# Last expert layer: one accumulating write a pass, other engines for some low parts and for the index cast, the table in pieces, the shared expert's halves summed in PSUM

**Profiler page.** How to read it: one execution, slowest core, us unless ns; L and a number is a source line. 1 busy time by engine, 2 the same in 40 slices (tenths; PEclk the granted TensorE clock), 3 DMA queues, 4 the chain that set the end, 5 groups by cost and what they waited for, 6 DMA issues and landing times.

```text
span 2499.1 us, 66229 instructions
## 1 busy us (share of the span) xinstructions
PE 2159.9 (86%) x27363; PEld 1777.4 (71%) x27363; DVE 1525.4 (61%) x3375; ACT 1263.7 (51%) x3488; POOL 1141.6 (46%) x1215
## 2 busy tenths in 40 slices
PE   5899999999989999479968999999754779889896
PEld 4688888878858888369955666666543668778785
DVE  6867667776435665467637666567335556656564
ACT  4654555444237776146536766575321445545453
POOL 2444343433234434248755352101455376676766
PEclk9899999999999999589989999998667889999898
DMA  4010110101021000125440000000123465565654
GB/s 149 16 36 11 37 36 28 37 11 67 3 89 34 19 19 19 60 77 119 102 96 2 2 2 2 28 2 2 56 100 118 141 189 136 137 140 143 145 134 79
DMA packets 115724, 163.88 MB, mean 66 GB/s; under 512 B 31968, under 2 KB 92000, under 8 KB 114016
## 3 DMA queue, kind: packets, MB, share of 16 engines
q1 hardware_dynamic: 89024, 119.27, 15.0%
q0 software_dynamic: 26400, 40.39, 8.5%
HBM read 116.39 MB, written 43.23 MB: 64 GB/s over the span
## 4 chain that ended last, share of the span: by engine, by line
PE 62%; POOL 10%; DVE 10%; issue 10%; ACT 4%; another core or an unknown queue 2%; DMA 1%; SPq 0%; POOLq 0%; DVEq 0%; ACTq 0%
PE bank L3069 9%; PE bank L1903 7%; PE bank L802 4%; POOL out L3325 4%; PE bank L1490 4%; PE bank L892 3%; PE bank L902 3%; PE bank L906 2%; POOL f_wp L3315 2%; PE bank L1571 2%; DVE a_acc L1005 2%; PE bank L2310 2%; PE bank L1555 1%; PE bank L2730 1%
## 5 line engine op out<-in xcount | busy, mean ns | idle before, releaser
L3069 PE MATMUL bank<-f_exT,f_wp 128*128 128x512 f32 (+1 forms) x1392 | 320.7, 383 | 88.6 <-POOL f_wp L3315 61.9
L3069 PEld LDWEIGHTS bank<-f_exT,f_wp 128*128 128x128 f32 x1392 | 246.4, 202 | 132.6 <-POOL f_wp L3315 65.2
L3315 POOL TENSOR_TENSOR f_wp<-wa,f_wp 128x768 fp32r<-128x768 f32 x96 | 189.6, 2068 | 106.8 <-ACT f_wp L3251 106.8
L1005 DVE SCALAR_TENSOR_TENSOR a_acc<-a_praw,a_convw,a_acc 128x256 f32<-128x256 f32 x345 | 197.8, 580 | 9.5 <-ACT a_acc L1150 1.2
L3069 PE MATMUL bank<-f_wp,f_Hp 128*128 128x256 f32 x1272 | 181.4, 290 | 19.9 <-DVE X L3228 15.0
L3069 PEld LDWEIGHTS bank<-f_wp,f_Hp 128*128 128x128 f32 x1272 | 168.8, 195 | 27.8 <-DVE X L3228 15.7
L3325 POOL DMA_INDIRECT out<-f_Y,f_id x98 | 152.5, 1556 | 67.7 <-DVE f_Y L3238 36.3
L3213 DVE TENSOR_TENSOR bank<-bank,f_G 128x512 f32<-128x512 f32 (+1 forms) x124 | 76.7, 619 | 162.7 <-PE bank L3069 149.8
L3274 ACT ACTIVATE f_G<-bank 128x512 f32<-128x512 f32 (+1 forms) x124 | 66.7, 538 | 204.8 <-PE bank L3069 174.7
L1088 DVE COPY_PREDICATED wa<-masks,bank 128x512 f32<-128x512 uint8 x128 | 93.4, 733 | 103.1 <-PE bank L906 103.1
L304 POOL TENSOR_SCALAR rs<-mv 128x2 f32<-128x2 f32 x42 | 10.7, 255 | 318.3 <-DVE mv L285 317.8
(11 more groups left out here) (463 smaller groups left out, 5968.7 us busy)
## 6 DMA issues: line engine op xcount, KB each, us to landing
wa<-in_f_w SPq DMA_DIRECT2D x118, 384.0 KB
wa<-in_c_w SPq DMA_DIRECT2D x64, 256.0 KB, 3.1
f_ex<-blocks SPq DMA_DIRECT2D x20, 584.0 KB
wb<-grown SPq DMA_DIRECT2D x4, 1536.0 KB, 7.4
a_KQg<-grown SPq DMA_DIRECT2D x4, 1536.0 KB, 7.0
a_E<-decays SPq DMA_DIRECT2D x16, 256.0 KB, 3.9
f_ex<-blocks SPq DMA_DIRECT2D x9, 292.0 KB
X<-in_x SPq DMA_DIRECT2D x4, 512.0 KB, 5.3
```

The lines of the kernel that those rows point to most:

```text
L1005: i = v.e.scalar_tensor_tensor(A_, praw[:, c, :, j:j + BT_], convw[:, c, j:j + 1], A_, ALU.mult, ALU.add)
L3069: i = t.e.matmul(out_, lhsT[x], rhs[y], start=n == 0 and k == 0, stop=n == 2 and k == nk - 1, skip_group_check=True)
L3315: g.e.tensor_tensor(wp[:, 1], w, whole(wp[:, 0]), ALU.subtract).then_inc(split_done.sem, 1)
```

**Old kernel.**

| | before |
|---|---|
| time, median of 3 runs | 2492.82 us (2479.92 to 2493.77) |
| profiled execution, its time and its span | 2500.87 us, 2499.1 us |
| TensorE matmul busy (PE) | 2159.9 us, 86% |
| VectorE busy (DVE) | 1525.4 us, 61% |
| ScalarE busy (ACT) | 1263.7 us, 51% |
| GpSimd busy (POOL) | 1141.6 us, 46% |
| granted TensorE clock, mean | 0.917 |

**Reference program.**

```python
x = x + _L1_ffn_ref(_layernorm(x), ...)        # B, T, D = 2, 1024, 256

def _L1_ffn_ref(hidden_states, gate_w, gate_bias, expert_gate, expert_up, expert_down, shared_gate, shared_up, shared_down):
    x = hidden_states.reshape(-1, H)
    topk_idx, topk_w = _gate(x, gate_w, gate_bias)          # 8 of 32 experts a token
    g = jnp.einsum('th,eih->eti', x, expert_gate)           # I = 128
    u = jnp.einsum('th,eih->eti', x, expert_up)
    outs = jnp.einsum('eti,ehi->eth', jax.nn.silu(g) * u, expert_down)
    gathered = jnp.take_along_axis(jnp.transpose(outs, (1, 0, 2)), topk_idx[:, :, None], axis=1)
    final = (gathered * topk_w[:, :, None]).sum(1)
    shared = _mlp(residuals, shared_gate, shared_up, shared_down)   # 2 * I wide
    return final.reshape(orig_shape) + shared
```

**Patch.** The order of the shared passes is turned, so that both halves of the shared expert follow each other on the same 512 tokens and add up in one bank; VectorE adds to X once for both. The low parts of the first 28 weights, and of one (large tile) or two (small tile) of four after that, are made by VectorE, the others by GpSimd. A tile's accumulating writes stand one in a pass, the first where the block of them stood. ScalarE casts the row numbers. The table is worked out in four pieces in passes 9 to 12, instead of at once in pass 7. The second half of the routing stands about one pass later.

```diff
-            NEX, NR, NWP, NH_, LAG, EARLY = NE1 + NSH, 4, 5, 3, 2, 22
+            NEX, NR, NWP, NH_, LAG, EARLY = NE1 + NSH, 4, 5, 3, 2, 28
...
-            weight_of = lambda p: p // 4 if p < NSP else p - NSP + NSH
+            weight_of = lambda p: p % NSH if p < NSP else p - NSP + NSH
...
+            on_dve = lambda k: k < EARLY or (k - NSH) % EB in ((1,) if slots[(k - NSH) // EB] == BIG else (1, 3))
...
-            at_pass = {2: second[0:2], 3: second[2:4], 4: second[4:6], 5: second[6:8], 6: second[8:], 7: [("table",)]}
+            at_pass = {2: [("ln", "F", last)], 3: second[0:2], 4: second[2:5] + [("high", 3)], 5: second[5:8], 6: second[8:]}
+            at_pass.update({NSP + 1 + i: [("table", i)] for i in range(4)})
...
-                t, j = tile_of(p - LAG - 1)
-                if t >= 0 and j == EB - 1:
-                    order += [("scatter", t)] + [s for s in late_sends if s[2] == t + 4]
+                t, j = tile_of(p - LAG - EB)
+                if 0 <= t < NTILE and j < slots[t] // P:
+                    order += [("scatter", t, j)]
+                    if j == 3:
+                        order += [s for s in late_sends if s[2] == t + 4]
...
     # tensor, down
-                        free(t, *s)
+                        part, parts_ = (p % NSH, NSH) if p < NSP else (0, 1)
+                        if part == 0:
+                            free(t, *s)
...
-                                      (wp[:, 0, 2 * D:3 * D], wp[:, 1, 2 * D:3 * D]), 0, 1)
-                        i.then_inc(b.filled, 1)
+                                      (wp[:, 0, 2 * D:3 * D], wp[:, 1, 2 * D:3 * D]),
+                                      part == 0 and (m == 0 or parts_ == 1), part == parts_ - 1)
+                        if part == parts_ - 1:
+                            i.then_inc(b.filled, 1)
...
     # vector, split, prep and down
-                        if k < EARLY:
+                        if on_dve(k):
...
-                        if t > 3:
-                            v.wait_ge(scattered, 16 * tiles_before[t - 3])
                         e_ = ex[t % 2]
-                        v.step(v.e.tensor_copy(ido[t % 4][:, 0:n], e_[:, 0:n, D + NE1]))
...
+                        if p < NSP and p % NSH < NSH - 1:
+                            continue
...
     # scalar
+                    elif what == "prep":
+                        t = s[1]
+                        n = slots[t] // P
+                        rows_arrived(c, t)
+                        if t > 3:
+                            c.wait_ge(scattered, 16 * tiles_before[t - 3])
+                        c.e.activation(ido[t % 4][:, 0:n], ex[t % 2][:, 0:n, D + NE1], ACT.Copy).then_inc(ids_ready.sem, 1)
...
     # gpsimd
-                    elif what == "split" and s[1] >= EARLY:
+                    elif what == "split" and not on_dve(s[1]):
...
-                        t = s[1]
-                        n = slots[t] // P
-                        downs_emptied(g, NSP + EB * t + EB - 1)
-                        g.wait_ge(prepared.sem, prepared.at[t,])
+                        _, t, m = s
+                        emptied(g, "down", NSP + EB * t + EB - 1, m // 2)
+                        g.wait_ge(ids_ready.sem, ids_ready.at[t,])
                         g.wait_ge(out_begun, 64)
                         if t:
                             g.wait_ge(scattered, 16 * tiles_before[t])
-                        for m in range(n):
-                            g.e.indirect_dma_start(out_rows, bass.IndirectOffsetOnAxis(ido[t % 4][:, m:m + 1], 0),
-                                                   Y[t % 2][:, m, :], None, bounds_check=B * T - 1,
-                                                   compute_op=ALU.add).then_inc(scattered, 16)
+                        g.e.indirect_dma_start(out_rows, bass.IndirectOffsetOnAxis(ido[t % 4][:, m:m + 1], 0),
+                                               Y[t % 2][:, m, :], None, bounds_check=B * T - 1,
+                                               compute_op=ALU.add).then_inc(scattered, 16)
```

More of the change, by code:

```diff
@@ L2904, in stage_f @@
             spare_in, out_begun, scattered = sem("f_spare_in"), sem("f_out_begun"), sem("f_scattered")
-            high_done, low_dve, split_done, x_high, x_low, hidden, high_ready, ex_high, prepared = (
+            high_done, low_dve, split_done, x_high, x_low, hidden, high_ready, ex_high, prepared, ids_ready = (
                 count(n) for n in ("high_done", "low_dve", "split_done", "x_high", "x_low", "hidden",
-                                               "high_ready", "ex_high", "prepared"))
+                                               "high_ready", "ex_high", "prepared", "ids_ready"))
             entries = sorted([((i + 0.5) / NBIG, i) for i in range(NBIG)] + [((i + 1) / NSMALL, NBIG + i) for i in range(NSMALL)])
@@ L2916, in stage_f @@
             tile_of = lambda p: divmod(p - NSP, EB)
-            weight_of = lambda p: p // 4 if p < NSP else p - NSP + NSH
-            first_pass = lambda k: 4 * k if k < NSH else k - NSH + NSP
-            last_pass = lambda k: 4 * k + 3 if k < NSH else k - NSH + NSP
+            weight_of = lambda p: p % NSH if p < NSP else p - NSP + NSH
+            first_pass = lambda k: k if k < NSH else k - NSH + NSP
+            last_pass = lambda k: NSP - NSH + k if k < NSH else k - NSH + NSP
             size = lambda p: 4 * P if p < NSP else slots[tile_of(p)[0]]
+            on_dve = lambda k: k < EARLY or (k - NSH) % EB in ((1,) if slots[(k - NSH) // EB] == BIG else (1, 3))
             halves = lambda p: size(p) // (2 * P)
             second = route_steps(1)
-            at_pass = {2: second[0:2], 3: second[2:4], 4: second[4:6], 5: second[6:8], 6: second[8:], 7: [("table",)]}
+            at_pass = {2: [("ln", "F", last)], 3: second[0:2], 4: second[2:5] + [("high", 3)], 5: second[5:8], 6: second[8:]}
+            at_pass.update({NSP + 1 + i: [("table", i)] for i in range(4)})
             late_sends = [("send", n, b) for b in range(NB4) for n in range(NTH, NT)]
[L2926 to L2932, removed]
+            order = [("split", 0), ("high", 0), ("stat", "F", last), ("split", 1)] + sends[SENT_AHEAD:] + [("norm", "F", last)]
+            for p in range(NP + LAG + 6):
                 order += at_pass.get(p, [])
+                if p in (1, 2):
+                    order += [("high", p)]
                 if p == 6:
@@ L2941, in stage_f @@
                     order += [("up", p)]
-                for k in range(NW):
-                    if k and first_pass(k) - 2 == p:
+                for k in range(NSH, NW):
+                    if first_pass(k) - 2 == p:
                         order += [("split", k)]
@@ L2975, in stage_f @@
                     high_ready.mark(s[1])
+                elif what == "down" and s[1] < NSP and s[1] % NSH:
+                    before = ("down", s[1] - 1, s[2])
+                    at[s] = at[before]
+                    at[s].at[k] = at[s].at[("F",) + before]
                 elif what == "down":
@@ L2985, in stage_f @@
                     prepared.mark(s[1])
+                    ids_ready.mark(s[1])
                 elif what == "split":
                     high_done.mark(s[1])
-                    (low_dve if s[1] < EARLY else split_done).mark(s[1])
+                    (low_dve if on_dve(s[1]) else split_done).mark(s[1])
             x_done["F"] = [(out_begun, 64), (scattered, 16 * tiles_before[NTILE])]
@@ L2996, in split_made @@
             def split_made(e, k):
-                c = low_dve if k < EARLY else split_done
+                c = low_dve if on_dve(k) else split_done
                 e.wait_ge(c.sem, c.at[k,])
@@ L3041, in load_rows @@
                         y.wait_ge(prepared.sem, prepared.at[t - 2,])
+                        y.wait_ge(ids_ready.sem, ids_ready.at[t - 2,])
                     y.e.dma_start(ex[t % 2][:, 0:n, :],
@@ L3057, in sync @@
                         for n4 in range(4):
-                            downs_emptied(y, NSP - 4 + n4)
+                            downs_emptied(y, 2 * n4 + 1)
                             tiles = slice(4 * n4, 4 * n4 + 4)
@@ L3064, in sync, with three @@
                     fetch(k)
-            def three(t, out_, lhsT, rhs, k, nk):
+            def three(t, out_, lhsT, rhs, first, last_):
                 for n, (x, y) in enumerate(((1, 0), (0, 1), (0, 0))):
-                    i = t.e.matmul(out_, lhsT[x], rhs[y], start=n == 0 and k == 0, stop=n == 2 and k == nk - 1,
-                                   skip_group_check=True)
+                    i = t.e.matmul(out_, lhsT[x], rhs[y], start=n == 0 and first, stop=n == 2 and last_, skip_group_check=True)
                 return i
@@ L3093, in tensor @@
                         if p < NSP:
-                            tok = slice(p % 4 * 4 * P, (p % 4 + 1) * 4 * P)
-                            t.wait_ge(x_low.sem, x_low.at[p % 4,])
+                            tok = slice(p // NSH * 4 * P, (p // NSH + 1) * 4 * P)
```

(44 more changed lines are left out.)

**After the run.** New time over old: 0.9774, so faster.

The changed kernel takes 2436.13 us in the median of 10 runs (2420.32 to 2450.9) against 2492.79 us before (2479.92 to 2497.7): 56.7 us less, a ratio of 0.9774, interval 0.9741 to 0.9807. The ratio leaves out the longest of the ten, an execution in the slower of two states that some executions show. In a later set of runs it was 0.9748, interval 0.972 to 0.9776. The profiled execution took 2414.11 us (span 2412.3), less than any of the 10, as that of before (2500.87 us) took more than any of its 10; the difference of the two profiles, 87 us, overstates the gain. 10 us of it lie in the five stages ahead, whose code is the same in both (the last add of the fifth starts at 1839.9 us before and at 1830.1 us after).

What follows compares the result with a forecast made beforehand. TensorE bounds 2040 to 2456 us, itself held up 61.9 us by GpSimd's low parts. Gain 91 us, less a quarter, leaves 68: 2492.8 - 68 = 2425 us, between 2398 and 2462.

Steps and rivals of the forecast that it cites:

- the idle time and the low clock together: Last stage, 2040 to 2456 us: with no idle time and clock 1.00, 416 us become 325, a gain of 91.
- a quarter off for new short waits: Last stage: VectorE's splits ahead of bank work and each tile's later first write cut the gain from 91 to 68 us.
- short of order and not of time: GpSimd, 2040 to 2456 us: busy 293.45 of 416 us; a 2.07 us low part queues behind two to four 1.55 us writes.
- the split of the block and the move of 37 low parts: Last stage: one write a pass, and 37 more low parts on VectorE; GpSimd loses 37 x 2.07 = 77 us.
- VectorE's load would stay as it was: Last stage: VectorE pays 37 x 0.948 = 35 us for low parts and loses 29 casts, 34.7 us in all.
- the rest of the change at nothing: Table's pieces and shared expert's halved adds count nothing: the expert's rows arrive at about the same time either way.
- The way to slower that it named: GpSimd waits some 4 us for a landing in each of 28 tiles: 112 us instead of 62, about 2543 us; slower 0.03.

Runs made afterwards that it cites:

- the two parts alone: The kernel before with only one accumulating write a pass and the change's low parts moved to VectorE: 2413.15 us, ratio 0.9723.

**Why the gain came, and was smaller than forecast.**

**The main cause.** GpSimd's order, not its load. A tile's four accumulating writes held GpSimd for 7 us, and the low parts of the next weights queued behind them; TensorE waited 61.9 us in 16 pieces for those. After such a gap it ran at the lower clock: 12 products took 5.49 us at a granted clock of 0.50 instead of 2.96 us at 1.00. The routed stretch, from the 13th to the 49th and last half tile whose transposed rows ScalarE copies (2046 to 2451 us in the kernel before), took 335.2 us after the change instead of 404.4. None of that wait is left in it, and its granted clock goes from 0.92 to 1.00.

**The forecast named this cause, and its size for the routed tiles was met.** It said that the idle time and the low clock together were worth 91 us, took a quarter off for new short waits, and put the gain of the routed tiles at 68 us; the routed stretch gained 69.2 us in the first profile, 70.5 and 71.4 in two more. 49.2 us of it are idle time, and TensorE's busy time fell by 20.1 us at the higher clock. That the quarter came out near is in part luck, as it was no more than a round figure: new short waits left only 8.0 us idle, and about 8 us more were missing because the busy time fell to 327.2 us and not in proportion to the clock (347.25 x 0.92 = 319.5). Why it fell no further is open.

**It held that GpSimd was short of order and not of time: right, and shown.** With the low parts that the change had moved given back to GpSimd and the rest of the change kept, the block split among it, GpSimd worked 284.88 us in a routed stretch of 348.9 us, as much as before in 404.4, and TensorE waited 9.1 us for it in the last stage.

**It took the split of the block and the move of 37 low parts as two steps to one gain, without asking whether both were needed.** Either brings most of it: with the block put back into the changed kernel the routed stretch took 331.3 us, no longer than with both, and with the moved low parts put back 348.9 us, 56 of the 69 us gained. The two do not add up, since they cure one queue: either the block is broken up, or the low parts that stand behind it are made elsewhere. In the kernel before, moving only the 24 low parts right behind a block to VectorE, with the block as it was, gave 0.9726 of the time (0.9712 to 0.974), the whole gain as far as can be measured.

**It said VectorE's load would stay as it was, 35 us of low parts in and 34.7 us of casts out.** The first half held (37 of 949 ns). The second did not: the casts left, but the step behind them, the spread of the row weights, which takes 0.21 to 0.28 us alone, now takes 27.5 us in all instead of 5.3. The slow part had not been the cast itself: with no low part running on GpSimd it took 0.16 to 0.20 us, and beside one it ended only with the low part (below). VectorE was busy 263.96 us in the routed stretch instead of 249.85. Moving the casts gained nothing that can be seen: with the casts left on VectorE, and both the split and the moved low parts, the routed stretch took 333.8 us.

**It counted the rest of the change at nothing; this is the term that was probably mis-sized.** The rest is the new order of the shared expert's passes and of the routing, the table in pieces and the casts. It argued that the first tile's rows come at about the same time either way, and TensorE does wait 8 to 11 us for those rows now where it had waited longer for VectorE's adds to X. But with the new order the time from the end of the fifth stage to the 13th half tile took 204.5 to 217.2 us in five profiles, and with the old one 196.0 to 206.5 us in three, 10 us less in the mean. 69 us less 10, with 6 us that came back at the end (from the 49th half tile on, 48.2 us before and 42.6 after), would be 65 us; 56.7 and 62.9 were timed in two sets of runs. What is missing to these is not explained; the end of the five stages ahead, whose code is the same in all, alone varied by 17 us between profiles. That the second half of the routing stands a pass later, and the rows with it, is a likely reason for the 10 us, but it was argued only: no run undid that part alone. Nor do the times settle the 10 us: the ratios with and without the rest (0.9748 and 0.9774, against 0.9723) have intervals that touch, and on the chip where both ran, the one execution of the whole change took 2415.7 us, within the 2408.8 to 2417.0 us of the two parts alone.

**The way to slower that it named did not come.** It had GpSimd waiting some 4 us for a landing in each of 28 tiles, 112 us. GpSimd waits 29.5 us in 16 pieces, at most 3.7 us, and the low parts behind were no longer what TensorE needed next. With the writes in one block that wait was 3.0 us: the split brings a wait that the block did not have.

**What to carry to other kernels.**

When an engine with idle time to spare still ends the waits of the busiest one, look at what stands right ahead of the late instruction in its queue: breaking up that block or moving only the instruction behind it takes most of the wait away, and the two gains do not add up. A gap on TensorE is worth its length and the low clock behind it (49 and 20 us here). Before an instruction is moved because it is slow, see whether it is slow by itself: one that only waits can hand its time to the next.

**What the runs showed of the hardware.**

A low part that runs on GpSimd can hold up an instruction on VectorE until it is done. The cast of the row numbers in the kernel before, alone and beside a low part:

```profile
1950.83 0.16 DVE L3197 CAST f_id<-f_ex 128x4 uint32<-128x4 f32 x1
...
2199.23 1.86 POOL L3315 TENSOR_TENSOR f_wp<-wa,f_wp 128x768 fp32r<-128x768 f32 x1 [1.44 <-ACT f_wp L3251]
...
2199.35 1.77 DVE L3197 CAST f_id<-f_ex 128x4 uint32<-128x4 f32 x1
```

All 23 casts that met a low part took 1.30 to 1.78 us and ended 0.02 to 0.03 us after it; the six that met none took 0.16 to 0.20 us. Two places in the changed kernel, the spread of the row weights with a low part under way on GpSimd and at the end of one:

```profile
2096.30 0.70 DVE L3223 TENSOR_TENSOR bank<-bank,f_G 128x512 f32<-128x512 f32 x1 [1.25 <-PE bank L3076]
2096.32 1.86 POOL L3332 TENSOR_TENSOR f_wp<-wa,f_wp 128x768 fp32r<-128x768 f32 x1 [0.64 <-ACT f_wp L3261]
2096.91 1.36 DVE L3214 TENSOR_TENSOR f_spread<-f_ex,f_onehot 128x64 f32<-128x64 f32 x1
2098.30 0.26 DVE L3215 TENSOR_REDUCE f_wsel<-f_spread 128x8 f32<-128x64 f32 x1
```

```profile
2185.29 1.86 POOL L3332 TENSOR_TENSOR f_wp<-wa,f_wp 128x768 fp32r<-128x768 f32 x1 [4.45 <-ACT f_wp L3261]
...
2187.05 0.28 DVE L3214 TENSOR_TENSOR f_spread<-f_ex,f_onehot 128x128 f32<-128x128 f32 x1
```

The spread, which reads two operands from SBUF, ends at 2098.27, 0.09 us after GpSimd's low part (2098.18), and all 21 of them end 0.08 to 0.19 us after one; started 0.1 us before a low part ends, it takes 0.28 us. The product ahead of it (L3223), with one operand in PSUM, runs beside the low part at its usual 0.70 us. The Trainium skill ("GPSIMD Engine Reference", Specifications) says that GpSimd shares its SBUF interfaces with VectorE and that VectorE instructions with two SBUF inputs contend for them; this trace agrees, and shows the size: 1.03 and 1.68 us in the mean instead of 0.28 and 0.21 us. The cast, with one operand from SBUF, was held in the same way. The same page (Engine selection) calls GpSimd about twice as slow on elementwise work with two inputs; here a low part takes 1.86 us there and 0.949 us on VectorE.
